# Sixteen-head attention: scores of four heads as four 32-row tiles, a branch per step, and three copies moved to VectorE

**Profiler page.** How to read it: one execution, slowest core, us unless ns; L and a number is a source line. 1 busy time by engine, 2 the same in 40 slices (tenths; PEclk the granted TensorE clock), 3 DMA queues, 4 the chain that set the end, 5 groups by cost and what they waited for, 6 DMA issues and landing times.

```text
span 477.6 us, 9506 instructions
## 1 busy us (share of the span) xinstructions
PE 436.0 (91%) x3026; PEld 224.9 (47%) x3026; DVE 250.8 (53%) x916; ACT 318.4 (67%) x433; POOL 137.5 (29%) x176
## 2 busy tenths in 40 slices
PE   5998999866998999999999999999999999689990
PEld 3776787642232343344243244244334334467880
DVE  0376775664334476466466466466556145530552
ACT  2665574003698889888889889988988999112330
POOL 7021122123002023422422522512403322550675
PEclk9999998996799999999999999999999999989996
DMA  7493000029494395395296297198098000004750
GB/s 212 98 289 90 27 0 2 2 88 164 109 169 50 112 136 68 126 166 72 94 178 90 75 171 93 39 193 110 22 195 109 18 1 22 6 24 113 222 166 30
DMA packets 36335, 47.19 MB, mean 99 GB/s; under 512 B 6512, under 2 KB 26876, under 8 KB 35272
## 3 DMA queue, kind: packets, MB, share of 16 engines
q1 hardware_dynamic: 34248, 43.64, 46.7%
q0 software_dynamic: 2048, 3.07, 1.9%
HBM read 28.26 MB, written 20.02 MB: 101 GB/s over the span
## 4 chain that ended last, share of the span: by engine, by line
PE 71%; DVE 9%; SPq 7%; issue 4%; ACT 3%; POOL 3%; DMA 2%; DVEq 1%; POOLq 0%; ACTq 0%
PE pv L865 23%; PE unit L850 15%; PE misc L735 4%; PE unit L559 3%; PE unit L620 2%; PE unit L976 2%; PE unit L598 2%; PE misc L768 2%; ACT probs L1502 2%; PE misc L780 2%; SPq L382 2%; PE misc L797 2%; PE misc L743 2%; PE unit L607 1%; SPq L412 1%
## 5 line engine op out<-in xcount | busy, mean ns | idle before, releaser
L1502 ACT ACTIVATE probs<-unit 128x1024 f32<-128x1024 f32 x256 | 250.4, 1030 | 47.4 <-PE unit L850 31.4
L865 PE MATMUL pv<-probs,v 128*32 128x512 f32 x1024 | 138.1, 612 | 1.7 <-DVE oT L1189 0.7
L850 PE MATMUL unit<-stack_q,stack_k 34*128 34x512 f32 x512 | 99.6, 458 | 4.8 <-ACT probs L1502 2.5
L850 PEld LDWEIGHTS unit<-stack_q,stack_k 34*128 34x128 f32 x512 | 41.0, 187 | 60.7 <-ACT probs L1502 44.6
L865 PEld LDWEIGHTS pv<-probs,v 128*32 128x32 f32 x1024 | 20.3, 108 | 46.7 <-issue 27.7
L1636 POOL DMA_INDIRECT dispatch<-rows,slot x32 | 32.6, 1018 | 30.4 <-DVE slot L1298 18.9
L1620 POOL TENSOR_TENSOR rstd_t<-eps_t,half_power 128x4 f32<-128x4 f32 x8 | 8.4, 1056 | 96.3 <-DVE eps_b L1219 96.3
L559 PE MATMUL unit<-ident,identb 128*128 128x256 bf16 x230 | 29.1, 286 | 1.2 <-DVE abs_all L1088 0.4
L1132 DVE TENSOR_SCALAR parts_k<-misc 128x512 uint32<-128x512 uint32 x8 | 5.5, 692 | 39.1 <-PE misc L735 39.1
L285 POOL TENSOR_SCALAR norm_f_eps<-norm_f_moments 128x4 f32<-128x4 f32 x8 | 1.8, 226 | 83.7 <-DVE norm_f_moments L278 83.7
L1020 DVE TENSOR_REDUCE neg_max<-unit 128x1 f32<-128x128 f32 (+3 forms) x32 | 15.6, 488 | 19.5 <-PE unit L599 18.7
(11 more groups left out here) (192 smaller groups left out, 653.3 us busy)
## 6 DMA issues: line engine op xcount, KB each, us to landing
stack_k<-parts_dram_k SPq DMA_DIRECT2D x28, 256.0 KB
stack_q<-parts_dram_q SPq DMA_DIRECT2D x28, 256.0 KB
parts_dram_k<-parts_k SPq DMA_DIRECT2D x8, 512.0 KB, 2.8
parts_dram_q<-parts_q SPq DMA_DIRECT2D x8, 512.0 KB, 2.8
dispatch<-empty_row SPq DMA_DIRECT2D x1, 2080.0 KB, 11.9
oT<-in_L_attn_x SPq DMA_DIRECT2D x8, 256.0 KB, 4.1
wi<-in_L_ffn_wi SPq DMA_DIRECT2D x8, 256.0 KB, 3.6
wo<-in_L_ffn_wo SPq DMA_DIRECT2D x8, 256.0 KB, 3.3
```

The source lines that it names most:

```text
L850: last = nc.tensor.matmul(unit_of(par, w)[:, i, :], stack_k[rows, par, q, mt * P:(mt + 1) * P], stack_q[rows, par, q, :], start=True, stop ...
L865: last = nc.tensor.matmul(pv[QUAD * j:QUAD * (j + 1), :], v1[:, par, mt, g * HPG + j, :], probs[:, (2 * v + j // 2) % 4, j % 2, :], start= ...
L1502: nc.scalar.activation(probs[:, w % 4, :, :], unit_of(par, w)[:], ACT.Exp).then_inc(exp1_done, 1)
```

**Old kernel.**

| | before |
|---|---|
| time, median of 3 | 479.85 us (478.98 to 480.0) |
| profiled execution: time / span | 479.41 us / 477.6 us |
| TensorE busy | 436.0 us (91%) |
| ScalarE busy | 318.4 us (67%) |
| VectorE busy | 250.8 us (53%) |
| share of TensorE in the chain that ended last | 71% |
| scores / outputs / exponentials, busy | 99.6 / 138.1 / 250.4 us |

**Computes.**

```python
q = split_heads(x @ Wq.T + x @ Aq.T @ Bq.T / 16)      # 16 heads, 8 features each; k and v alike
attn = softmax(q @ k.T * 8 ** -0.5, axis=-1)          # 512 x 512 for each head and batch
out = (attn @ v).reshape(b, n, 128)
x = layernorm(x + out @ Wo.T + out @ Ao.T @ Bo.T / 16 + bo)
```

**Patch.** The scores of the four heads of a step are four matmuls of 32 rows each, in row tiles at 0, 32, 64 and 96. The two shift rows leave the stack; they are two-row matmuls of their own, in the side of a branch that is taken when the flag is set. The flag is read once per batch and tested at each step. The scores of a step are released together, by the exponential of the first unit of the step before. `probs` has eight buffers in place of four. Stack loads of a batch are 16 transfers in place of 10. The copies x2T (except the first batch's), attnT and tokT (except the last batch's) are made by VectorE.

```diff
-STACK = PAIRS * HD + PARTS
-TWIN = 64
-STACK_LOADS = 2 + 2 * 2 * PARTS
+STACK_LOADS = 2 * 2 * HPG
+DEPTH = 8
...
-        probs = sb("probs", [P, 4, 2, SEQ])
+        probs = sb("probs", [P, DEPTH, 2, SEQ])
...
-                def scores(b, par, w):
-                    wait(pe, exp1_done, UNITS * b + max(w - 2, w // 2 - 1))
-                    for i in range(2):
-                        rows = slice(TWIN * i, TWIN * i + STACK)
-                        last = nc.tensor.matmul(unit_of(par, w)[:, i, :], stack_k[rows, par, q, mt * P:(mt + 1) * P],
-                                                stack_q[rows, par, q, :], start=True, stop=True, tile_position=(TWIN * i, 0))
-                    last.then_inc(s1_ready, 1)
...
+            def quad(b, par, u, shifted):
+                g, mt = u // NT, u % NT
+                for j in range(HPG):
+                    rows = slice(QUAD * j, QUAD * (j + 1))
+                    last = nc.tensor.matmul(score_bank(par, u, j), stack_k[rows, par, g, mt * P:(mt + 1) * P],
+                                            stack_q[rows, par, g, :], start=True, stop=not shifted,
+                                            tile_position=(QUAD * j, 0))
+                    if not shifted and j % 2:
+                        last.then_inc(s1_ready, 1)
+
+            def scores(b, par, u, flag):
+                wait(pe, exp1_done, UNITS * b + 2 * u - 1)
+                with pe.If(flag == 1):
+                    quad(b, par, u, True)
+                    for j in range(HPG):
+                        rows = slice(QUAD * j, QUAD * j + PARTS)
+                        last = nc.tensor.matmul(score_bank(par, u, j), shift_k[rows, :], shift_q[rows, g, :],
+                                                start=False, stop=True, tile_position=(QUAD * j, 0))
+                        if j % 2:
+                            last.then_inc(s1_ready, 1)
+                with pe.Else():
+                    quad(b, par, u, False)
...
-                for v in range(last_step):
-                    scores(b, par, 2 * v + 1)
-                    scores(b, par, 2 * v + 2)
+                scores(b, par, 0, flag)
+                for v in range(last_step + 1):
+                    if v < last_step:
+                        scores(b, par, v + 1, flag)
                     if v:
                         outputs(b, par, v - 1)
                     elif not is_first(b):
                         outputs(b - 1, 1 - par, last_step)
                     between(b, par, v)
...
                 if prep:
+                    copy_x2T(b + 1)
                     split(b + 1, 1)
...
                 if post:
+                    copy_attnT(b - 1)
                     finish_attn(b - 1)
...
                 if post:
+                    copy_tokT(b - 1)
                     default_rows(b - 1)
...
-                    wait(act, pv_done, GROUPS * NT * b + w // 2 - 1)
-                    nc.scalar.activation(probs[:, w % 4, :, :], unit_of(par, w)[:], ACT.Exp).then_inc(exp1_done, 1)
-
-                    if w == 2 * 1 + 2 and not is_last(b):
-                        copy_x2T(b + 1)
-                    if w == 2 * 5 + 2 and not is_first(b):
-                        copy_attnT(b - 1)
-                    if w == 2 * 11 + 2 and not is_first(b):
-                        copy_tokT(b - 1)
+                    wait(act, pv_done, GROUPS * NT * b + w // 2 - DEPTH // 2 + 1)
+                    nc.scalar.activation(probs[:, w % DEPTH, :, :], unit_of(par, w)[:], ACT.Exp).then_inc(exp1_done, 1)
```

More of the change, by code:

```diff
@@ L41 @@
 PAIRS = PARTS * PARTS
-STACK = PAIRS * HD + PARTS
-TWIN = 64
-HEAD_PAIRS = HEADS // 2
 HIGH = 0xFFFFF000
-STACK_LOADS = 2 + 2 * 2 * PARTS
+STACK_LOADS = 2 * 2 * HPG
+DEPTH = 8
 UNITS = GROUPS * NT * 2
@@ L124, in build @@
         empty_row = sb("empty_row", [P, ROW])
-        shift_one = sb("shift_one", [PARTS, SEQ])
-        shift_zero = sb("shift_zero", [PARTS, SEQ])
+        shift_one = sb("shift_one", [PARTS, P])
         w0 = sb("w0", [P, 4, P])
@@ L182, in build @@
         wide = sb("wide", [1, 2], I32)
[L183 to L186, removed]
+        stack_q = sb("stack_q", [P, 2, GROUPS, SEQ], F32R)
+        stack_k = sb("stack_k", [P, 2, GROUPS, SEQ], F32R)
+        stage_q = sb("stage_q", [P, SEQ], F32R)
+        stage_k = sb("stage_k", [P, SEQ], F32R)
+        shift_q = sb("shift_q", [QUAD * (HPG - 1) + PARTS, GROUPS, SEQ], F32R)
+        shift_k = sb("shift_k", [QUAD * (HPG - 1) + PARTS, P], F32R)
         shift = sb("shift", [P, NT * HEADS])
@@ L307, in build @@
         attn_rstd_done = {n: sem(f"rstd_{n}_done") for n in "tbd"}
-        N_CONST = 13
+        N_CONST = 12
         constants = sem("constants")
@@ L343, in build @@
         shiftT_ready, shiftT_split = sem("shiftT_ready"), sem("shiftT_split")
-        shift_step, pair_staged = sem("shift_step"), sem("pair_staged")
+        shift_step, quad_staged = sem("shift_step"), sem("quad_staged")
         shift_stored, shift_loaded = sem("shift_stored"), sem("shift_loaded")
@@ L409, in _ @@
                          empty_row[:].unsqueeze(1).to_broadcast([P, SLOTS // P, ROW])).then_inc(dispatch_cleared, 16)
[L410 to L414, removed]
+            for j in range(HPG):
+                sp.dma_start(shift_k[QUAD * j:QUAD * j + PARTS, :].bitcast(F32), shift_one[:]).then_inc(stack_ones_set, 16)
             def load_wi(e, par):
@@ L430, in load_keys @@
             def load_keys(par, first, n, loaded):
[L432 to L435, removed]
+                src = parts_dram[1][par].rearrange("i (d h) n -> (i d) h n", d=HD)
+                for j in range(HPG):
+                    for c in range(2):
+                        at = QUAD * j + c * PARTS * HD
                         sp.dma_start(stack_k[at:at + PARTS * HD, par, first:first + n, :].bitcast(F32),
-                                     src[:, s * HEAD_PAIRS + first:s * HEAD_PAIRS + first + n, :]).then_inc(loaded, 16)
+                                     src[:, j * GROUPS + first:j * GROUPS + first + n, :]).then_inc(loaded, 16)
             def load_queries(par, first, n, loaded):
-                for c in range(2):
-                    for s in range(2):
-                        at = TWIN * s + c * PARTS * HD
+                for j in range(HPG):
+                    for c in range(2):
+                        at = QUAD * j + c * PARTS * HD
                         src = parts_dram[0][par, c:c + PARTS].rearrange("i (d h) n -> (i d) h n", d=HD)
                         sp.dma_start(stack_q[at:at + PARTS * HD, par, first:first + n, :].bitcast(F32),
-                                     src[:, s * HEAD_PAIRS + first:s * HEAD_PAIRS + first + n, :]).then_inc(loaded, 16)
+                                     src[:, j * GROUPS + first:j * GROUPS + first + n, :]).then_inc(loaded, 16)
             def stack_parts(b, par):
-                here = HPG // 2 if is_first(b) else HEAD_PAIRS
+                here = 1 if is_first(b) else GROUPS
                 wait_apart(sp, pv_done, GROUPS * NT * (b - 1))
[L454 to L457, removed]
                 for n in (1, 0):
@@ L466, in stack_parts @@
                 load_queries(par, 0, here, stack_loaded[par])
-                if here < HEAD_PAIRS:
-                    load_keys(par, here, HEAD_PAIRS - here, late_heads_loaded)
-                    load_queries(par, here, HEAD_PAIRS - here, late_heads_loaded)
+                if here < GROUPS:
+                    load_keys(par, here, GROUPS - here, late_heads_loaded)
+                    load_queries(par, here, GROUPS - here, late_heads_loaded)
             def shift_rows(b, par):
@@ L477, in shift_rows @@
                     if is_first(b):
-                        sp.wait_ge(late_heads_loaded, 16 * (STACK_LOADS - 2))
-                    with sp.Fori(0, HEAD_PAIRS) as q:
-                        wait_apart(sp, max1_taken, HEADS * NT * b + 2 * NT * q + NT)
+                        sp.wait_ge(late_heads_loaded, 16 * STACK_LOADS)
+                    with sp.Fori(0, GROUPS) as g:
+                        wait_apart(sp, max1_taken, HEADS * NT * b + HPG * NT * g + NT)
                         for stage, stack in ((stage_q, stack_q), (stage_k, stack_k)):
[L482 to L486, removed]
+                            sp.dma_start(stage[:].bitcast(F32),
+                                         stack[:, par, bass.ds(g, 1), :].rearrange("k g n -> k (g n)").bitcast(F32)) \
+                                .then_inc(quad_staged, 16)
                     sp.wait_ge(shiftT_split, b + 1)
@@ L489, in shift_rows @@
                     sp.wait_ge(shift_stored, 16 * (b + 1))
-                    for s in range(2):
-                        dst = stack_q[TWIN * s + PAIRS * HD:TWIN * s + STACK, par, :, :].bitcast(F32)
+                    for j in range(HPG):
+                        dst = shift_q[QUAD * j:QUAD * j + PARTS, :, :].bitcast(F32)
                         for t in range(NT):
```

(115 more changed lines are left out.)

**Forecast.** The prediction took TensorE's work as the bound, with ScalarE nearly even after the change. Saving 2.5 us a batch over 8 batches gives 20 us, perhaps less half a microsecond for transfers: 460 us, between 447 and 481.

**After the run.** The kernel now needs 2.4% more time.

| | before | after |
|---|---|---|
| time, median of 4 | 479.42 us (478.02 to 480.0) | 490.56 us (490.04 to 491.44) |
| ratio after / before | | 1.0239 (1.0211 to 1.0267) |
| profiled execution: time / span | 479.41 / 477.6 us | 490.04 / 488.2 us |
| a batch of the attention, from one x2T turn to the next | 36.7 to 37.1 us | 35.6, 39.1, 36.9, 42.6, 37.7, 38.2 us |

The account below looks back on a forecast made before the run.

Parts of the forecast that it names:

- TensorE's list binds, ScalarE has 4 us a batch to spare: In the sixteen-head attention, TensorE is busy 36.48 of a batch's 37.00 us and binds; ScalarE, at 32.79, has some 4 spare.
- Four row tiles take 0.33 to 0.40 us where two pairs took 0.66: Score matmuls of a step: one group replaces two pairs, saving 0.26 to 0.33 us a step, 4.2 to 5.3 a batch.
- The 32.5 us that TensorE was to need: TensorE's predicted work per attention batch after the saving on score matmuls, about 32.5 us.
- Three copies come off ScalarE and VectorE can take them: Per batch, ScalarE loses three copies of 0.59 us; VectorE gets them beside 22.59 us of work, with little room at batch end.
- A batch takes 34.5 us: Attention batch after the change: 34.5 us, 2.5 us less than before, with TensorE and ScalarE nearly even.
- Six more transfers ahead of the first scores give back half a microsecond: Before the first batch's scores, six more transfers may cost half a microsecond of the gain.
- The sum: Whole attention: 2.5 us less a batch, times 8, is 20 us gained; half a microsecond may be given back.
- The counter case: Branch after each step's exponential wait: 0.5 us exposed in 128 steps adds 64 us, about 524 us; chance of slower 0.20.

**Why the forecast went the wrong way.**

The main cause of the slower kernel is the branch that TensorE takes in each of the 128 steps, and about half of its price arises only because the first scores of a batch come late, at the boundaries between batches. With the branches alone left out (the shift of a flagged batch is then not applied) the changed kernel took 469.7 us against 490.6; with branches that hold one semaphore increment each it took 488.6. When the first scores of the next batch were put ahead of the last outputs as well, the pair stood at 466.5 and 475.1 us. So the branches cost 18.9 us in the order that the change chose and 8.6 us in the mended one (by the ratios to the kernel before 17.5 and 10.2 us). With the order alone mended and the full branch kept the kernel took 481.4 us.

Point by point:

- *TensorE's list binds, ScalarE has 4 us a batch to spare.* Right for the kernel before.
- *Four row tiles take 0.33 to 0.40 us where two pairs took 0.66.* The direction is right, the size is off: 0.44 us in the chain of the changed kernel, so 0.22 us a step and 3.5 us a batch are won on TensorE where 4.2 to 5.3 were taken. The 32.5 us that TensorE was to need is also not what this sum gives (31.2 to 32.3 from 36.48); with neither branches nor late first scores it was busy for 33.0.
- *Three copies come off ScalarE and VectorE can take them.* Borne out: with the copies put back the kernel took 494.8 us, 4 us more, though the intervals overlap.
- *A batch takes 34.5 us.* This is nearly what the design does with neither branches nor late first scores, where the batches took 34.7 to 35.4 us; in the changed kernel they took 35.6 to 42.6.
- *Six more transfers ahead of the first scores give back half a microsecond.* Too small: from the transposes of the first batch's input to the first scores it is 3.3 us longer than before, and the chain runs through SyncE's issues of the sixteen stack loads, 7.0 us of them. The kernel without branches shows this too.
- *The sum had no term for the batch boundary or for the branch.* This is the step that failed. The counter case named the branch, at 0.5 us of exposed time in each step and 64 us in all, and the chance of a slower kernel was put at one in five. The measured price is smaller and half of it is in another place. Where TensorE waits for ScalarE, the gap from the end of an exponential to the scores is 0.30 us in the chain against 0.04 before; where TensorE is still at work on the matmuls ahead, the chain goes from them to the scores without a gap and the branch is hidden. With the first scores early, 128 branches cost 8.6 us, 0.07 us each. At the boundary nothing hides it: flag read, skip and branch follow the outputs of step 14, TensorE is idle for 0.67 us at a plain boundary (4.3 us at the loop's back edge) and ScalarE for 0.7 to 5.3 us, 15.1 us over the seven boundaries against 3.7 before. Without branches, in the same order, it was 8.1 us.
- *What hung on that.* The sum had no term for the clock either, as if a gap on TensorE cost only its own length. It cost more: after the boundary at 308 us, where TensorE was busy for 0.89 of 3 us, the granted clock was 0.57 for the next 4 us, and outputs took 1.67 us in place of 1.00. With the gap made short the batch ran at 1.00.

The warning was in the code and the trace before. Scores were issued one double bank at a time there, the last of a batch right ahead of the outputs of step 14, and ScalarE stood only 0.42 us at such a boundary. The change releases both units of a step with one wait and issues the last scores a step earlier. So by the code and the durations the slack at the boundary is one exponential, 0.97 us, for outputs of 1.0 us, a flag read, two branches and the scores.

On the price of a branch, the Trainium skill, Advanced Engine Details and Errata, section Control Flow Timing, gives about 108 ns for a compare-and-branch and 51 ns for an unconditional one. By the page's figures the two together would take an estimated 0.16 us. The chain here has 0.26 us more for the whole construct, so the trace agrees in the order of size and not in the figure.

The Trainium skill, Runtime: NRT & Kernel Launch, section Instruction fetch mechanics, says that instructions come in blocks of 16 KiB into a store of 128 KiB for TensorE, that prefetch is purely sequential, and that a taken branch to a target outside the current window of two pages has to fetch it first. The size of the blocks agrees (37 packets, 0.61 MB in the changed kernel). The page puts 256 instructions in a block; by that, a pass over the two batches of the loop, with over 1000 matmuls and weight loads, would be an estimated four blocks or more, and the jump back would have to fetch. This does not agree: batches 2 to 5 are two passes of the loop, and in the kernel before the second pass, jump back included, fetched nothing on the instruction queue. In the changed kernel it fetched 7 blocks. The measurement decides.

What stays open: no run went back to ten stack loads, so their price is read from the chain alone. By the transposes for the second batch, which stand within the first, the changed kernel is 3.7 us late. The kernels without branches begin them at 119.5 and 120.5 us (119.6 before), but not because the loads cost them nothing: from the same transposes for the first batch, ahead of the attention, to these they took 23.6 us, against 24.6 in the changed kernel and 19.7 before. Their profiled executions had only come to the earlier transposes 2 to 4 us sooner than the other two, which nothing here explains. The wider release of scores and the deeper `probs` were not run by themselves either.

**What to carry to other kernels.**

When two engines are made nearly even, look for the places where the pipeline is refilled (batch boundaries, loop back edges), and count what stands between the last work of one engine and the first of the next; a cost that is hidden behind other work in the inner steps is paid there in full. Issue the first work of the next batch, with its flag reads and branches, ahead of the last work of this one; that alone was worth 9 us with the full branches, some 13 with tiny ones and 3 to 6 without. A branch in the inner step also lengthens the code of a loop that had been held whole. One branch per batch with a copy of the steps on either side might avoid both costs; no run tried it.

**What was not expected of the hardware.**

- Two gaps of 0.67 and 1.4 us on TensorE around one group of scores (0.89 us of work in 3.00) were followed by a window of 4 us at a granted clock of 0.57; the back edge's 4.3 us gap was followed by a window of 6.95 us at 0.53.
- The body of a loop need not be fetched again in its next pass: no instruction block on the trace's queue in the second pass before, 7 once a dead side of eight score and shift matmuls stood in each of 16 steps.
- Four 32-row tiles side by side took 0.44 us for a group in the chain, two pairs of 34 rows 0.66 us: two thirds, not a half.
